# Scale rows sent ahead of the third half megabyte with the decode steps placed anew, and gate and up of the second block computed with x1 as the loaded operand and the activations transposed

**Trace summary.** One profiled execution on the slowest core, in us unless ns is written; L12 is line 12 of the kernel. 1 busy time (PEld: TensorE's weight loads), 2 busy tenths in 40 slices (PEclk: granted clock), 3 DMA queues, 4 the chain that ended last, 5 costly groups with the idle time before them and its releaser, 6 DMA issues.

```text
span 134.6 us, 1782 instructions; the slowest of 8 cores (132.4 to 134.6 us)
## 1 busy us (share of the span) xinstructions
PE 108.2 (80%) x720; PEld 93.9 (70%) x720; DVE 90.6 (67%) x143; ACT 81.8 (61%) x91; POOL 13.9 (10%) x16
## 2 busy tenths in 40 slices
PE   0009800297999999959999999999999999997981
PEld 0005100297999999949999999999999734366971
DVE  0356999999999999999999995000000592289352
ACT  3698899999999999999999982000001300034200
POOL 0002100001840000000000000019900000000000
PEclk9999999999999888888888888888888888888887
DMA  3999999999999999999999999930000000000002
GB/s 94 255 284 335 320 307 302 331 348 312 271 302 283 317 377 292 367 349 347 328 305 329 330 291 330 319 138 0 0 0 5 0 0 0 0 0 0 0 0 78
DMA packets 7367, 27.75 MB, mean 206 GB/s; under 512 B 624, under 2 KB 1088, under 8 KB 6848
## 3 DMA queue, kind: packets, MB, share of 16 engines
q1 hardware_dynamic: 6976, 25.76, 59.6%
q0 software_dynamic: 384, 1.89, 4.6%
HBM read 27.39 MB, written 0.26 MB: 205 GB/s over the span
## 4 chain that ended last, share of the span: by engine, by line
PE 53%; DVE 19%; DMA 17%; ACT 6%; issue 2%; SPq 1%; DVEq 0%; POOLq 0%
PE ps L758 18%; PE ps L733 11%; DMA cond_f<-in_cond_w,index 10%; PE ps L820 9%; DVE ring L492 9%; DMA ring<-in_nf_q 7%; DVE ring L511 5%; PE ps L750 5%; ACT ring L359 4%; PE ps L718 3%; PE ps L862 2%; PE ps L775 2%; PE ps L812 1%; DVE quant L664 1%; PE ps L762 1%
## 5 line engine op out<-in xcount | busy, mean ns | idle before, releaser
L359 ACT ACTIVATE ring<-ring 128x1024 int32<-128x1024 int32 (+8 forms) x67 | 73.3, 1155 | 4.5 <-DMA ring<-in_first 2.0
L492 DVE TENSOR_SCALAR ring<-ring 128x1024 int32<-128x1024 int32 (+7 forms) x66 | 47.1, 745 | 2.7 <-DMA ring<-in_nf_q 1.7
L718 PE MATMUL ps<-yt,ring 128*128 128x128 f32 x224 | 28.9, 298 | 2.3 <-DVE ring L511 1.6
L718 PEld LDWEIGHTS ps<-yt,ring 128*128 128x128 f32 x224 | 28.4, 212 | 2.8 <-DVE ring L511 1.9
L758 PE MATMUL ps<-x1t,w1g 128*128 128x128 f32 x88 | 19.6, 310 | 0.0
L758 PE MATMUL ps<-x1t,w1u 128*128 128x128 f32 x88 | 19.4, 308 | 0.0
L758 PEld LDWEIGHTS ps<-x1t,w1g 128*128 128x128 f32 x88 | 15.7, 223 | 0.2
L758 PEld LDWEIGHTS ps<-x1t,w1u 128*128 128x128 f32 x88 | 15.7, 223 | 0.0
L733 PE MATMUL ps<-ht,ring 128*128 128x128 f32 x112 | 15.5, 308 | 0.1
L733 PEld LDWEIGHTS ps<-ht,ring 128*128 128x128 f32 x112 | 15.2, 223 | 0.3 <-issue 0.3
L750 PE MATMUL ps<-xt,cond_f 128*128 128x128 f32 x32 | 6.7, 404 | 9.8 <-DMA cond_f<-in_cond_w,index 9.8
(11 more groups left out here) (62 smaller groups left out, 69.7 us busy)
## 6 DMA issues: line engine op xcount, KB each, us to landing
ring<-in_nf_q SPq DMA_DIRECT2D x9, 1024.0 KB, 19.0
w1g<-in_w_g SPq DMA_DIRECT2D x4, 704.0 KB, 25.7
w1u<-in_w_u SPq DMA_DIRECT2D x4, 704.0 KB, 24.7
w1d<-in_w_d SPq DMA_DIRECT2D x2, 1280.0 KB, 25.7
scale_dn<-in_sc_dn SPq DMA_DIRECT2D x1, 1792.0 KB, 19.5
consts<-in_rows SPq DMA_DIRECT2D x1, 1152.0 KB, 16.2
ring<-in_nf_q SPq DMA_DIRECT2D x2, 512.0 KB, 7.5
wqg<-in_wq_gu SPq DMA_DIRECT2D x1, 1024.0 KB, 17.3
```

The source lines that it names most:

```text
L359: act_.activation(code(p, written), code(p, read), ACT.Copy, scale=a, bias=b).then_inc(step_done[p], 1)
L492: dve.tensor_scalar(code(p, written), code(p, read), a, b, ALU.mult, ALU.add).then_inc(step_done[p], 1)
L718: mm = pe.matmul(ps[:, GU_BANKS[j], (slot + g) * P:(slot + g + 1) * P], w[:, (2 * k + g) * P:(2 * k + g + 1) * P], yt[:, k, :], start=(k = ...
```

**Starting point.**

| | before |
|---|---|
| median of 3 runs | 135.39 us (135.04 to 135.44) |
| the profiled execution's own time | 136.44 us |
| its span on the slowest core | 134.6 us |
| spans of the 8 cores | 132.4 to 134.6 us |
| TensorE busy, weight loads | 108.2 us (80%), 93.9 us (70%) |
| VectorE busy | 90.6 us (67%) |
| ScalarE busy | 81.8 us (61%) |
| DMA | 27.75 MB, mean 206 GB/s |

**Computes.**

```python
# x: (8, 128, 512); per sequence: one adapter id for each layer
x = x + _L0_ffn_ref(_L0_cond_ref(x, L0_cond_weight, itok_B_3_7), ...)       # cond: x @ w[id].T
# _L0_ffn_ref: Wg, Wu, Wd = NF4_CODE[q] * absmax, blocks of 64; hidden M = 1792
g = jnp.einsum('bsh,mh->bsm', x, Wg); u = jnp.einsum('bsh,mh->bsm', x, Wu)
return jnp.einsum('bsm,hm->bsh', jax.nn.silu(g) * u, Wd)

x = x + _L1_ffn_ref(_L1_cond_ref(x, ..., itok_B_2_6, 0), ...)
# _L1_cond_ref: F = 1376, LoRA of rank 16 picked by id, scale 0.5
gate = lora_add(jnp.einsum('bnh,fh->bnf', x, W_gate), x, A_gate, B_gate)
up = lora_add(jnp.einsum('bnh,fh->bnf', x, W_up), x, A_up, B_up)
act = jax.nn.silu(gate) * up
return lora_add(jnp.einsum('bnf,hf->bnh', act, W_down), act, A_down, B_down)
# _L1_ffn_ref: x quantized per token to 8 bit, gate/up with I = 256, silu(g) * u, quantized again, down
```

**Change tried.** The two small loads of the scales, `spread_f` and `scale_rows`, are issued ahead of the third half megabyte of codes (`code(2)`) in place of behind it. The order of the decode steps and their split between ScalarE (67 steps before, 69 after) and VectorE (66 and 64) is another one throughout. In the second block x1 is the loaded operand for gate and up, and the weights stream past it, up to 512 columns at a time; gate and up so come out with the tokens on the partitions, in `act_tok`. The LoRA products are turned in the same way, one for each quad and matrix. Eleven blocks of the activation are then transposed by TensorE into the bank that held the gate, and ScalarE copies them to `act_t` for the down projection. The steps left out of the diff below are more of the same two lists.

```diff
+        act_tok = later("act_tok", [S, F1], F32, F1 * 4)
...
+        def quad_columns(i):
+            return slice(i * 4 * P, min((i + 1) * 4 * P, F1))
+
         def quad_psum(i, g):
-            return ps[:, QUAD_BANK[i][g], 0:len(quad(i)) * S].rearrange("p (f s) -> p f s", s=S)
+            n = quad_columns(i)
+            return ps[:, QUAD_BANK[i][g], 0:n.stop - n.start]
...
             sp.dma_start(code(1, I32), nf_q[0][:, half(0):2 * half(0)]).then_inc(half_in[1], 16)
-            sp.dma_start(code(2, I32), nf_q[1]).then_inc(half_in[2], 16)
             sp.dma_start(spread_f[:], spread).then_inc(spread_in, 16)
             sp.dma_start(scale_rows[:].rearrange("r (u n) -> r u n", u=SPREAD_UNITS), sc_rows.rearrange("u r n -> r u n")
                          ).then_inc(scale_rows_in, 16)
+            sp.dma_start(code(2, I32), nf_q[1]).then_inc(half_in[2], 16)
             sp.dma_start(code(3, I32), nf_q[2]).then_inc(half_in[3], 16)
...
             step(0, 0)
             step(0, 1)
             step(0, 2)
-            step(1, 1)
-            step(1, 2)
-            step(1, 3)
+            step(0, 3)
+            step(0, 4)
+            step(0, 5)
             step(1, 4)
-            step(2, 1)
-            step(2, 2)
+            step(1, 5)
+            step(1, 6)
             step(3, 0)
-            step(3, 1)
-            step(3, 2)
+            step(2, 4)
+            step(2, 5)
+            step(2, 6)
             step(4, 0)
             step(4, 1)
             step(4, 2)
             step(4, 3)
             step(4, 4)
             step(4, 5)
-            step(4, 6)
-            step(5, 5)
+            step(6, 0)
             step(6, 1)
+            step(5, 6)
             copy_y()
             step(7, 0)
+            step(6, 3)
             step(8, 0)
-            step(6, 3)
             silu_h(0)
...
             act_.wait_ge(pe_t, 1)
             act_.activation(t_sb[:], ps[0:R_ROWS, T_BANK, 0:S], ACT.Copy, scale=0.5).then_inc(t_done, 1)
-            for i in range(QUADS):
+            def silu_act(i):
                 act_.wait_ge(pe_quad, 2 * i + 2)
-                act_.activation(act_t[:, quad(i)[0]:quad(i)[-1] + 1, :], quad_psum(i, 0), ACT.Silu).then_inc(a_silu, 1)
+                act_.activation(act_tok[:, quad_columns(i)], quad_psum(i, 0), ACT.Silu).then_inc(a_silu, 1)
+
+            def copy_turned(i):
+                act_.wait_ge(pe_turn, i + 1)
+                whole = [f for f in quad(i) if f < FT - 1]
+                act_.activation(act_t[:, whole[0]:whole[-1] + 1, :].rearrange("p f s -> p (f s)"),
+                                ps[:, QUAD_BANK[i][0], 0:len(whole) * S], ACT.Copy).then_inc(act_t_done, 1)
+                if FT - 1 in quad(i):
+                    n = (FT - 1) % 4 * S
+                    act_.activation(act_t[0:FLAST, FT - 1, :], ps[0:FLAST, QUAD_BANK[i][0], n:n + S], ACT.Copy
+                                    ).then_inc(act_t_done, 1)
+
+            silu_act(0)
+            silu_act(1)
+            copy_turned(0)
+            silu_act(2)
+            copy_turned(1)
+            copy_turned(2)
             act_.wait_ge(pe_td, TD_PARTS)
...
             indices()
             step(1, 0)
-            step(0, 3)
-            step(0, 4)
-            step(0, 5)
+            step(1, 1)
+            step(1, 2)
+            step(1, 3)
+            step(2, 0)
             step(0, 6)
-            step(2, 0)
+            step(2, 1)
+            step(2, 2)
+            step(2, 3)
             weights(0)
-            step(1, 5)
-            step(1, 6)
             weights(1)
-            step(2, 3)
-            step(2, 4)
-            step(2, 5)
-            step(2, 6)
-            weights(2)
+            step(3, 1)
+            step(3, 2)
             step(3, 3)
             step(3, 4)
+            weights(2)
             step(3, 5)
             step(3, 6)
             weights(3)
@@ -559,77 +583,76 @@
             step(5, 2)
             step(5, 3)
             step(5, 4)
-            step(6, 0)
+            step(4, 6)
+            step(5, 5)
             weights(4)
             weights(5)
-            step(5, 6)
             step(6, 2)
             weights(6)
             weights(7)
             step(7, 1)
-            step(8, 1)
+            step(6, 4)
             h_mul(0)
-            step(7, 2)
+            step(6, 5)
+            step(7, 3)
             step(8, 2)
-            step(6, 5)
             step(7, 4)
-            step(6, 6)
+            step(8, 3)
+            weights(8)
             h_mul(1)
...
             for i in range(QUADS):
-                a = act_t[:, quad(i)[0]:quad(i)[-1] + 1, :]
+                a = act_tok[:, quad_columns(i)]
                 dve.wait_ge(a_silu, i + 1)
                 dve.tensor_tensor(a, a, quad_psum(i, 1), ALU.mult).then_inc(a_done, 1)
...
             def quad_part(i, k):
-                for f in quad(i):
-                    for g, wt in enumerate((w1g, w1u)):
-                        n = f % 4 * S
-                        pe.matmul(ps[:, QUAD_BANK[i][g], n:n + S], wt[:, k, f * P:(f + 1) * P], x1t[:, k, :],
-                                  start=(k == 0 and f % 4 == 0), stop=False)
+                for g, wt in enumerate((w1g, w1u)):
+                    pe.matmul(quad_psum(i, g), x1t[:, k, :], wt[:, k, quad_columns(i)], start=(k == 0), stop=False)
 
             def lora_t(k):
                 return pe.matmul(ps[0:R_ROWS, T_BANK, 0:S], a_f[:, k * R_ROWS:(k + 1) * R_ROWS], x1t[:, k, :],
                                  start=(k == 0), stop=(k == HK - 1))
 
             def quad_lora(tiles):
-                for n in range(4):
-                    for i in tiles:
-                        for g in range(2):
-                            f = 4 * i + n
-                            if f >= FT:
-                                continue
-                            row = i % 2 * PAIR_ROW + g * UP_ROW
-                            rank = slice(row, row + RANK)
-                            at_ = (i // 2 * 4 + n) * P
-                            mm = pe.matmul(ps[:, QUAD_BANK[i][g], n * S:(n + 1) * S], b_f[rank, at_:at_ + P],
-                                           t_sb[rank, :], start=False, stop=(f == quad(i)[-1]))
-                            if f == quad(i)[-1]:
-                                mm.then_inc(pe_quad, 1)
+                for i in tiles:
+                    n = quad_columns(i)
+                    for g in range(2):
+                        row = i % 2 * PAIR_ROW + g * UP_ROW
+                        rank = slice(row, row + RANK)
+                        at_ = i // 2 * 4 * P
+                        pe.matmul(quad_psum(i, g), t_sb[rank, :], b_f[rank, at_:at_ + n.stop - n.start],
+                                  start=False, stop=True).then_inc(pe_quad, 1)
+
+            def turn_act(i):
+                pe.wait_ge(a_done, i + 1)
+                for f in quad(i):
+                    r = P if f < FT - 1 else FLAST
+                    mm = pe.transpose(ps[0:r, QUAD_BANK[i][0], f % 4 * S:(f % 4 + 1) * S], act_tok[:, f * P:f * P + r],
+                                      ident_f[:])
+                mm.then_inc(pe_turn, 1)
...
-                pe.wait_ge(a_done, i + 1)
+                pe.wait_ge(act_t_done, i + 1 if i < QUADS - 1 else i + 2)
...
             pe.wait_ge(t_done, 1)
             quad_lora(range(2))
             quad_part(QUADS - 1, HK - 1)
+            pe.wait_ge(ident_in, 16)
+            turn_act(0)
             quad_lora((QUADS - 1,))
-            for i in range(QUADS - 1):
-                down_lora(i)
-                down_main(quad(i))
+            turn_act(1)
+            down_lora(0)
+            down_main(quad(0))
+            turn_act(2)
+            down_lora(1)
+            down_main(quad(1))
             down_lora(QUADS - 1)
             down_main(range(4 * (QUADS - 1), FT - 1))
             pe.wait_ge(bd_in, 16)
             pe.wait_ge(td_done, 1)
             down_main((FT - 1,)).then_inc(pe_x2, 1)
 
-            pe.wait_ge(ident_in, 16)
             for k in range(HK):
                 mm = pe.transpose(ps[:, X1_BANK, k * P:(k + 1) * P], x1t[:, k, :], ident_f[:])
             mm.then_inc(pe_x1, 1)
```

More of the change, by code:

```diff
@@ L170, in build @@
         QUAD_BANK = ((0, 1), (2, 3), (4, 5))
-        assert QUADS <= len(QUAD_BANK)
+        assert QUADS == len(QUAD_BANK)
         T_BANK, DOWN_BANK, TD_BANK, X1_BANK = 7, 7, 6, 6
@@ L196, in build @@
         pe_quad, a_silu, a_done = sem("pe_quad"), sem("a_silu"), sem("a_done")
+        pe_turn, act_t_done = sem("pe_turn"), sem("act_t_done")
         pe_td, td_part, td_done, pe_x2, x2_done = (sem(n) for n in ("pe_td", "td_part", "td_done", "pe_x2", "x2_done"))
@@ L390, in _ @@
             step(4, 5)
-            step(4, 6)
-            step(5, 5)
+            step(6, 0)
             step(6, 1)
+            step(5, 6)
             copy_y()
             step(7, 0)
+            step(6, 3)
             step(8, 0)
-            step(6, 3)
             silu_h(0)
```

(108 more changed lines are left out.)

**Predicted.** The prediction took TensorE to bound the kernel from about 33 us to 120 us. It summed -0.8 us from the earlier scales and +0.5 us from the middle to -0.3 us: 135.1 us, range 134.1 to 136.4.

**After the run.** Change in run time: +1.9%.

| | before | changed |
|---|---|---|
| median of 4 runs | 135.21 us (134.92 to 135.44) | 137.83 us (137.23 to 138.59) |
| ratio, 95% interval | | 1.019 (1.0145 to 1.0234) |
| the profiled execution's own time | 136.44 us | 138.59 us |
| its span on the slowest core | 134.6 us | 136.8 us |
| median span of the 8 cores in it | 133.2 us | 134.2 us |

The change made the kernel 1.9% slower. The profiled execution of before was itself 1.2 us above the median of its runs, so the two traces show 2.2 us of the 2.6.

A forecast was written before the change was run, and what follows sets the result against it.

The forecast's parts named there:

- TensorE bounds the kernel from 33 to 120 us, and only one wait of 1.6 us can be won: First gate product to last down product: TensorE stands still long only once, 1.6 us, for a decoded block from VectorE.
- its case for "slower": Reordered steps don't shorten the 1.6 us wait, 512-column LoRA products stop overlapping, adding 1 us or more: 136.7 us; slower 0.26.
- Scales 1.7 us sooner, half of it saved off TensorE's 1.6 us wait: -0.8 us: At the start: spread scales sent ahead of a half megabyte land about 1.7 us sooner; half counted, 0.8 us.
- Gate and up 0.2 us less for each k: Second block, x1 loaded and weights streaming: 2752 columns in place of 2816, 0.2 us off each of four k, -0.8 us.
- LoRA products 0.4 us less: Second block: LoRA products of 1.30 and 1.02 us shrink by some 0.4 us if their row groups still overlap.
- The rival named for it: 512-column LoRA products no longer overlap by row groups: four take over 2 us in place of 1.30; part of slower, 0.26.
- Eleven transposes, 1.6 us, all on TensorE: Second block, ahead of the down projection: eleven new transposes, near 0.15 us each, add 1.6 us to TensorE.
- The second block's middle (gate, up, LoRA, transposes) comes to +0.5 us: Second block: gate and up -0.8, LoRA some -0.4, transposes +1.6, 0.1 us of rest at the first turn; +0.5 us.

**Why the prediction was wrong.**

It said 135.1 us, a hair faster than 135.39; the kernel took 137.83 us against 135.21, 2.6 us or 1.9% more, outside of the range of 134.1 to 136.4.

**Main cause.** Two parts cost, and nothing pays for them. The first is the new list of decode steps. It puts the scaling of one block (the 19th unit of codes, needed by a down product of the first block) behind two more decode steps on VectorE, so that it is handed over 1.3 us later behind the one before it. In the kernel before this block was ready 1.0 to 2.0 us ahead of TensorE in the timed pair's trace, and only 0.2 us ahead where the clock was higher. The least of the timed pair, core 2 (start us, us, instruction; the second row is three blocks, of which this is the last, begun at 77.15 us):

```profile
74.97 1.22 DVE L511 SCALAR_TENSOR_TENSOR ring<-ring,scale_dn 128x1024 f32<-128x1024 int32 x1
72.89 6.57 PE L733 MATMUL ps<-ht,ring 128*128 128x128 f32 x48
```

TensorE now stands still ahead of that block on every core: 0.2 to 1.0 us in the changed kernel's own trace (0.2 to 1.8 us, median 1.0, with a second, earlier block that is late on four cores), and 1.3 us where the clock was higher. With just those steps moved behind the block the pause shrank to 0.08 us on all eight cores and the ratio to the kernel before went from 1.021 (1.008 to 1.0345) to 1.009 (1.0019 to 1.0162). The new steps alone, with all else as before, cost 1.1% (1.006 to 1.0163). The second part is the turned gate and up: 0.8% alone (1.0043 to 1.0114), and in the timed pair's traces +1.34 us behind the third k, or +0.7 us with what gate and up had saved by then.

These trials ran where TensorE was granted 0.95 to 1.0 of its clock. In the timed pair, at 0.84 to 0.91, the whole loss is of the same size (1.9%), but how it divides there was not tried. Its traces show that the median core came to the late block at 77.4 us in both kernels, pause and all, having been granted a higher clock on the way, and that its 1.0 us more of span lies behind the first block's down products, where the turned part is. The 1.2 us that the slowest core lost on top came with a late start (its third half megabyte of codes landed at 10.4 us, before at 8.6 at the latest). That the new list, with nothing in reserve, is why this start was not made up is argued and not shown.

**Step by step.**

- *TensorE bounds the kernel from 33 to 120 us, and only one wait of 1.6 us can be won.* Right for core 0 of the kernel before, and the step that misled. An engine that never waits says nothing of how close those that feed it are: VectorE and ScalarE were full to 80 us, and on core 2 the block in question was ready at 76.2 us and asked for at 77.2, as above. The prediction asked what the reordered steps could give and priced nothing for what they could take; its case for "slower" had them leave the old wait in place, not make a new one. This is the step that failed most: the term left at nothing measured 1.1% alone.
- *Scales 1.7 us sooner, half of it saved off TensorE's 1.6 us wait: -0.8 us.* Wrong. The scales did come 2.9 us sooner, 6.4 in place of 9.3 us (the start of the product that spreads them, median of the cores). But VectorE waited for codes instead, whose third half megabyte was issued later for it. The moved loads alone measured 1.002 (0.9986 to 1.0058). In the changed kernel the first gate product began no earlier (32.6 against 32.2 us, median of the cores), and the wait that was to shrink was 2.0 to 2.4 us on every core (before 0.3 to 4.2). Emptying one wait at the start of a stream that is short of data only shows the next one.
- *Gate and up 0.2 us less for each k.* Right: 5.65 us in place of 5.87, 3.7% less, of which 2.3% fewer columns are a part.
- *LoRA products 0.4 us less.* Too much: 1.28 and 0.94 us in place of 1.30 and 1.02, 0.1 us. The rival named for it, that four long products of 16 rows no longer overlap, did not come about: four 16-row products of 512 columns took 1.28 us, where four full ones of the down projection take 4.42 us. (Each of these float32 products is two instructions in the profile. The prediction took the eight instructions in 4.42 us for eight products, so its "over 2 us" for four was too low by half.) The Trainium skill, "TensorEngine Tiling (Array Packing)", Key Properties, says that tiles of the array work independently and can do their loads and products in parallel; the trace agrees with it, 1.28 against 4.42 us.
- *Eleven transposes, 1.6 us, all on TensorE.* Right: 0.58 + 0.68 + 0.40 = 1.66 us. The Trainium skill, "TensorE: Matmul & The Clock Gate", Part 4: PE-mode transpose, says that the output goes to PSUM and has to be copied from there. That holds here as well, by ScalarE in 0.60 us for a full quad, and it costs TensorE nothing: the LoRA products of the third quad and the next transposes run meanwhile.
- *The second block's middle (gate, up, LoRA, transposes) comes to +0.5 us.* It was +0.7 us in the traces: -0.66 for three k, then +1.34 from the last of them to the end of the down projection. Alone, and at a higher clock, it was +0.9 us.

**How it adds up.** For the slowest cores: +0.9 us at the start, where codes landed late on this core; +2.3 us of waits between there and 98 us; -0.66 us of gate and up; about -1.7 us, the remainder, on a core that was granted 0.95 of the full clock in place of 0.81 from 60 to 81 us; +1.34 us at the end. That is the 2.2 us of span. That the clock is the remainder's cause is argued, not shown.

**What stays open.** How much of the 2.6 us is the late start of the slowest core, and whether the moved loads are to blame for it. Speaking for it: in the traces with the moved loads the third half megabyte landed as late as 12.2 us, with the old loads never behind 8.6, and with the loads moved as well the new steps cost 1.9% (1.0132 to 1.0249) in place of 1.1% alone (128.28 to 129.27 us in five executions, against 129.08 to 130.43 in five), where the loads by themselves cost nothing that can be told. Against it: with the old order of the loads in the changed kernel the ratio was 1.0183 (1.0128 to 1.0238) beside 1.0217 (1.0153 to 1.0282), no difference that can be told. So the moved loads are not shown to cause it, nor cleared. The late block was moved at the higher clock alone; what that gives at 0.81 was not measured.

**What to carry to other kernels.**

When a list of work is reordered on engines that are full, mark for each block when it is handed over and when its consumer reaches it; a consumer that "never waits" may be 1 us or just 0.2 us from waiting, and two short steps (1.3 us here) put ahead of a block then show at once, while the last block could be 2 us later and cost nothing. A load sent earlier is worth only what the next load behind it leaves: ask what the engine waits for after this wait. And count a transposed layout whole: here it saved 0.22 us for each k and asked 1.66 us of transposes for it.

**What the runs showed of the hardware.**

The granted clock was higher where TensorE waited more. In the stretch from 60 to 81 us its mean was 0.88 of 2.4 GHz (median of the cores) in the changed kernel, whose TensorE paused there for 0.7 to 3.9 us, and 0.83 before, with pauses of 0.8 us at most. Each mean is made of values that the rows show apart. Core 5 of the changed kernel, then core 0 of before (window, its length, busy us of PE, PEld, DVE, ACT and POOL with their instructions, granted clock, DMA share, GB/s):

```profile
58.00:62.00 4.00, 2.29 (x21) 2.10 (x19) 4.00 (x7) 4.00 (x6) 0.00 (x0) 1.00 0.97 322
62.80:66.00 3.20, 3.20 (x16) 3.20 (x16) 3.14 (x6) 3.20 (x5) 0.00 (x0) 0.50 1.03 348
73.00:81.00 8.00, 7.79 (x46) 6.53 (x45) 7.91 (x12) 7.97 (x10) 0.00 (x0) 0.81 1.02 335
```

```profile
42.00:60.00 18.00, 16.36 (x123) 16.14 (x122) 18.00 (x28) 18.00 (x23) 0.00 (x0) 0.81 1.00 335
```

Core 5 had stood still for 2.2 us, up to 62.5 us, and worked on at half the clock (1.2 GHz) from 62.7 to 66.1 us. Cores 0, 2 and 3 show the like; the other four stood still as long (2.0 to 2.4 us) and kept the full clock. So core 5, which paused for 2.5 us of the 21, still has a mean of 0.85. The drop to 0.81 came between 71 and 75 us on all eight cores of the changed kernel; before it came at 42 to 45 us on cores 0, 1, 4 and 5 and at 70 to 72 us on the others, in both traces within 0.2 us of each other for cores 0 and 1, 2 and 3, 4 and 5, 6 and 7. In no trace of the variants did it come at all, with the new list or the old. So it is not shown that pauses held it off in the changed kernel.

A higher or a lower clock changed little where decoding set the time. From the first down product to the late block seven cores of the changed kernel took 14.4 to 14.6 us (the eighth 13.8): three of them worked at half the clock for 3.4 us around its start, the other four paused for 0.5 and 0.8 us more in its place. The price of the list hangs on the clock for the same reason: where it was 0.97 the block had been ready just 0.2 us ahead of TensorE, where it was near 0.85, 1.0 to 2.0 us.

A load issued later landed later, and with more spread. The third half megabyte of codes, issued at 2.4 to 2.6 us in the changed kernel, landed at 7.4 to 11.2 us by core; issued at 1.6 to 1.7 us, before, at 7.2 to 8.6 us.
